# Regrouping TensorE's small products by tiling in a fused conv and mixture-of-experts block

**Profile.** The page is one execution under the profiler, slowest core; times in us unless marked ns, Lnnn a source line. Parts: engine busy times, 40 slices in busy tenths (PEclk is TensorE's granted clock), DMA queues, the critical chain, the costliest instruction groups (busy, mean ns, idle before and its releaser), DMA issues.

```text
span 1874.8 us, 41739 instructions
## 1 busy us (share of the span) xinstructions
PE 1732.0 (92%) x9209; PEld 615.5 (33%) x9209; DVE 1450.2 (77%) x4982; ACT 1212.3 (65%) x2223; POOL 890.5 (48%) x2292
## 2 busy tenths in 40 slices
PE   6999777899999999999999999999999999999999
PEld 2333223333333333333333333333333333333332
DVE  4888815887888877878788888878788788887875
ACT  5666477666666666666666666766666667555554
POOL 2444308645545455455455454454454554545410
PEclk8999858899999999999999999999999999999999
DMA  6888542211111121121212111211111211010000
GB/s 172 258 259 255 186 130 85 72 63 60 63 60 64 53 70 55 57 62 37 70 46 74 47 66 55 69 55 63 60 66 53 71 53 49 32 36 21 21 21 25
DMA packets 80633, 145.88 MB, mean 78 GB/s; under 512 B 14128, under 2 KB 71968, under 8 KB 80384
## 3 DMA queue, kind: packets, MB, share of 16 engines
q1 hardware_dynamic: 79424, 142.50, 23.7%
q10 hardware_dynamic: 960, 0.65, 0.2%
HBM read 78.43 MB, written 51.38 MB: 69 GB/s over the span
## 4 chain that ended last, share of the span: by engine, by line
PE 44%; DVE 20%; issue 20%; ACT 6%; POOL 6%; DVEq 2%; SPq 1%; POOLq 1%; DMA 0%; ACTq 0%
PE bank L744 12%; PE bank L719 9%; PE bank L646 6%; DVE hs L1184 4%; PE bank L730 4%; PE bank L740 4%; DVE oh L1220 4%; ACT hid L910 3%; DVE u L1174 3%; PE bank L682 2%; ACT sq L876 2%; PE bank L491 2%; DVEq L147 1%; DVE rl L1133 1%; PE bank L498 1%
## 5 line engine op out<-in xcount | busy, mean ns | idle before, releaser
L1184 DVE TENSOR_TENSOR hs<-bank,hid 128x448 f32<-128x448 f32 x896 | 551.8, 617 | 274.4 <-ACT hid L910 267.2
L910 ACT ACTIVATE hid<-bank,b1s 128x448 f32<-128x448 f32 x896 | 518.3, 629 | 112.7 <-PE bank L719 112.5
L719 PE MATMUL bank<-u,w1s 64*128 64x448 f32 x1792 | 459.0, 589 | 9.3 <-issue 6.8
L744 PE MATMUL bank<-hs,w2s 128*64 128x448 f32 x1792 | 436.4, 565 | 0.7 <-DVE hs L1184 0.7
L1345 POOL TENSOR_TENSOR rtz<-rt 112x8 f32<-112x8 f32 x336 | 67.0, 200 | 487.3 <-DVE rt L1165 469.6
L730 PE MATMUL bank<-ct,spread 32*128 32x448 bf16 x896 | 162.4, 357 | 65.9 <-DVE hs L1184 65.7
L719 PEld LDWEIGHTS bank<-u,w1s 64*128 64x128 f32 x1792 | 135.1, 185 | 181.6 <-issue 156.5
L1400 POOL TENSOR_TENSOR x1t<-x1t,u 128x448 f32<-128x448 f32 x112 | 127.3, 1137 | 110.5 <-DVE u L1174 110.5
L851 ACT ACTIVATE xs<-vt,par 64x448 bf16<-64x448 f32 x224 | 169.4, 756 | 15.8 <-DVE par L1089 14.3
L491 PE MATMUL bank<-vt,img_mean 128*32 128x448 f32 x448 | 149.5, 587 | 6.3 <-ACT vt L859 5.4
L646 PE MATMUL bank<-xs,cw_pass 128*64 128x448 bf16 x1344 | 154.5, 366 | 0.0
(11 more groups left out here) (133 smaller groups left out, 2868.2 us busy)
## 6 DMA issues: line engine op xcount, KB each, us to landing
v_scratch<-x1t SPq DMA_DIRECT2D x112, 224.0 KB, 2.9
out_dram<-ob SPq DMA_DIRECT2D x112, 224.0 KB, 2.0
vt<-v_scratch SPq DMA_DIRECT2D x16, 896.0 KB, 6.2
xin<-in_x_dram SPq DMA_DIRECT2D x16, 896.0 KB, 4.7
xs<-xs SPq DMA_DIRECT2D x224, 58.0 KB, 2.0
xin<-in_x_dram SPq DMA_DIRECT2D x56, 224.0 KB, 3.7
xs<-in_x_dram SPq DMA_DIRECT2D x56, 224.0 KB, 3.5
vt<-v_scratch SPq DMA_DIRECT2D x16, 672.0 KB, 4.0
```

The costliest lines, as they stand in the source:

```text
L719: pe.matmul(z_b[i][:, :CH], w1s[rows, m * 128:(m + 1) * 128], u[rows, k, :], start=True, stop=True).then_inc(z_ps, 1)
L744: mm = pe.matmul(rows[i], w2s[:, m, :], hs[:, 2 * (m % 2) + i, :], start=False, stop=(m == EP - 1))
L910: nc.scalar.activation(hid[:, 2 * (m % 2) + i, :], z_b[i][:, :CH], ACT.Gelu, bias=b1s[:, m:m + 1]).then_inc(h_done, 1)
L1184: nc.vector.tensor_tensor(hs[:, h, :], cb_b[i][:, :CH], hid[:, h, :], ALU.mult).then_inc(s_done, 1)
```

**Old kernel.**

| what | value |
|---|---|
| time, median of 3 runs | 1877.49 us (1876.69 to 1880.41) |
| the profiled execution's own time / its span | 1876.59 us / 1874.8 us |
| mean granted TensorE clock | 0.971; 1.00 from 1000 to 1400 us |
| TensorE (PE) busy | 1732.0 us, 92% |
| VectorE (DVE) busy | 1450.2 us, 77% |
| ScalarE (ACT) busy | 1212.3 us, 65% |
| GpSimd (POOL) busy | 890.5 us, 48% |
| mean DMA rate | 78 GB/s |

**Reference program.**

```python
# x: (32, 64, 56, 56) float32
def conv_ref(x, gamma, beta_bn, W, b):            # binary convolution
    xn = batchnorm(x) * gamma + beta_bn
    m = mean(abs(xn), channel); y = conv3x3(sign(xn), sign(W)) + b
    beta_map = box3x3(m)
    return relu(y * beta_map * alpha)              # alpha: mean |W| by output channel
x = x + conv_ref(ln_channel(x), ...)
t = to_tokens(x)                                   # a token for each pixel, 64 channels
t = t + moe(ln(t))                                 # 8 experts, top 2
def moe(tokens):
    out = tokens
    for e in range(8):
        h = gelu(tokens @ w1[e] + b1[e])
        out = out + combine[:, e:e + 1] * (h @ w2[e] + b2[e])
    return out
```

**Modification.**

`cs` and `ct` get 64 rows for each image in place of 32, and `spread` with them, so that `weights` has the 64-row tiling of `layer1`. GpSimd copies the routing parts to the second 32 rows, and `turn_parts` waits for that copy. `to_channels` (beta and deviation) and `turn_parts` are issued as two products side by side, each 128 rows by 64 columns or 64 columns of the turned tile, as `layer2` is. The b2 bias takes two passes of such pairs in place of three full-width products. On TensorE `weights` comes right behind `layer1`, and the others stand beside `layer2`; the turn of the sums comes behind the first `weights`, and `center2` behind `layer1` of m = 2. On ScalarE magnitude, sign and centring change places. `center2` itself stays as it is.

```diff
@@ -49,7 +49,7 @@
 HA = 3
 VA = 4
 PROW = 32
-KP = 2 * PROW
+KP = 4 * PROW
...
     spread = np.zeros((KP, EP * 128), np.float32)
-    pick = np.zeros((KP, 2, 128), np.float32)
+    pick = np.zeros((KP, 2, 2, C), np.float32)
     for i in range(2):
         for part in range(3):
             for e in range(NE):
                 o = (e // 2) * 128 + (e % 2) * C
-                spread[i * PROW + part * NE + e, o:o + C] = 1
-            pick[i * PROW + R_ROW + part, 0, i * C:(i + 1) * C] = 1
-            pick[i * PROW + B_ROW + part, 1, i * C:(i + 1) * C] = 1
+                spread[i * C + part * NE + e, o:o + C] = 1
+            pick[i * C + R_ROW + part, 0, i] = 1
+            pick[i * C + B_ROW + part, 1, i] = 1
...
-        b2s = sb("b2s", [KP, 3, 2, C], BF16)
+        b2t = sb("b2t", [KP, 3, C], BF16)
+        b2s = sb("b2s", [KP, 2, 2, C], BF16)
...
-        cs = sb("cs", [TP, 2, NT * 2, PROW], BF16)
+        cs = sb("cs", [TP, 2, NT * 2, C], BF16)
...
-        R_PICK, B_PICK = slice(EP * 128, EP * 128 + 128), slice(EP * 128 + 128, EP * 128 + 256)
+        R_PICK, B_PICK = EP * 128, EP * 128 + 2 * C
...
             def to_channels(dst, picks, rows):
 
-                return pe.matmul(dst[:, :CH], picks, rows, start=True, stop=True)
+                for i in range(2):
+                    o = picks + i * C
+                    mm = pe.matmul(dst[i * C:(i + 1) * C, :CH], spread[:, o:o + C], rows, start=True, stop=True)
+                return mm
...
                 b = (tau.r + j + COMB) % 2
-                (p, k), (e, ke) = ahead(tau, j, BPART), ahead(tau, j, COMB)
-                if p.live():
-                    pe.wait_ge(parts_ready, 7 * p.n + k + 1)
-                if e.live():
-                    pe.wait_ge(route_b, NRB * (7 * e.n + ke) + NRB)
+                pe.wait_ge(parts_ready, n + BPART + 1)
...
                 for t in range(NT):
-                    mm = pe.matmul(parts_bank(n)[0:KP, t * TP:(t + 1) * TP],
-                                   cs[:, b, 2 * t:2 * t + 2, :].rearrange("p i c -> p (i c)"), identb[0:TP, 0:TP],
-                                   start=True, stop=True)
+                    for i in range(2):
+                        mm = pe.matmul(parts_bank(n)[i * C:(i + 1) * C, t * TP:(t + 1) * TP], cs[:, b, 2 * t + i, :],
+                                       identb[0:TP, 0:TP], start=True, stop=True)
                 mm.then_inc(ct_ps, 1)
...
                 wait(pe, s_done, n)
                 for i in range(2):
-                    rows = slice(i * PROW, (i + 1) * PROW)
+                    rows = slice(i * C, (i + 1) * C)
                     pe.matmul(cb_b[i][:, :CH], spread[rows, m * 128:(m + 1) * 128], ct[rows, (e.r + k) % 2, :],
                               start=True, stop=True).then_inc(cb_ps, 1)
...
@@ -736,9 +736,9 @@
                 rows = [acc_b[i * C:(i + 1) * C, :CH] for i in range(2)]
                 if m == 0:
                     wait(pe, out_done, g)
-                    for part in range(3):
-                        pe.matmul(acc_b[:, :CH], b2s[:, part, :, :].rearrange("r i d -> r (i d)"),
-                                  ct[:, (e.r + k) % 2, :], start=(part == 0), stop=False)
+                    for q in range(2):
+                        for i in range(2):
+                            pe.matmul(rows[i], b2s[:, q, i, :], ct[:, (e.r + k) % 2, :], start=(q == 0), stop=False)
                 pe.wait_ge(s_done, 8 * g + 2 * m + 2)
                 for i in range(2):
                     mm = pe.matmul(rows[i], w2s[:, m, :], hs[:, 2 * (m % 2) + i, :], start=False, stop=(m == EP - 1))
@@ -749,6 +749,7 @@
                     e = tau.live()
                     if e:
                         layer1(tau, j, 0)
+                        weights(tau, j, 0)
                     early = filling(7 * tau.n + j)
                     if early:
                         on(tau, j, CONV, conv)
@@ -757,8 +758,6 @@
                         box_filter(tau + BOX_AHEAD, 7 * tau.n + j)
                     else:
                         turn_sums(tau, j)
-                    if e:
-                        weights(tau, j, 0)
                     on(tau, j, DONE, lambda p, k: layer2(p, k, EP - 1))
                     if boxing:
                         turn_sums(tau, j)
@@ -766,23 +765,22 @@
                         on(tau, j, CONV, conv)
                     if e:
                         layer1(tau, j, 1)
+                        weights(tau, j, 1)
                     on(tau, j, CONV, spread_beta)
                     if e:
-                        weights(tau, j, 1)
                         layer2(tau, j, 0)
+                        layer1(tau, j, 2)
+                        weights(tau, j, 2)
+                    on(tau, j, NORM, spread_rstd)
                     on(tau, j, CENT, center2)
                     if e:
-                        layer1(tau, j, 2)
-                    on(tau, j, NORM, spread_rstd)
-                    if e:
-                        weights(tau, j, 2)
                         layer2(tau, j, 1)
                     turn_parts(tau, j)
                     if e:
                         layer1(tau, j, 3)
+                        weights(tau, j, 3)
                     sums(tau, j)
                     if e:
-                        weights(tau, j, 3)
                         layer2(tau, j, 2)
...
                     on(tau, j, WEIGH, gap_tanh)
                     if e:
                         gelu(tau, j, 0)
-                    on(tau, j, SIGN, sign)
+                    on(tau, j, MAG, magnitude)
                     on(tau, j, CONV, relu)
                     if e:
                         gelu(tau, j, 1)
-                    on(tau, j, SIGN, magnitude)
-                    on(tau, j, CENT, centred)
+                    on(tau, j, SIGN, sign)
                     if e:
                         gelu(tau, j, 2)
+                    on(tau, j, CENT, centred)
                     copy_parts(tau, j)
                     if e:
                         gelu(tau, j, 3)
...
-                dve.wait_ge(b2_loaded, 16 * 6)
+                dve.wait_ge(b2_loaded, 16 * 12)
                 for part in range(3):
-                    for i in range(2):
-                        rows = slice(i * PROW, (i + 1) * PROW)
-                        own(nc.vector.tensor_copy(b2s[rows, part, i, :], b2f[rows, :]))
-                        if part < 2:
-                            own(nc.vector.tensor_tensor(b2f[rows, :], b2f[rows, :], b2s[rows, part, i, :], ALU.subtract))
+                    own(nc.vector.tensor_copy(b2t[:, part, :], b2f[:]))
+                    if part < 2:
+                        own(nc.vector.tensor_tensor(b2f[:], b2f[:], b2t[:, part, :], ALU.subtract))
+                for i in range(2):
+                    first, second = slice(i * C, i * C + PROW), slice(i * C + PROW, (i + 1) * C)
+                    for rows, q, part in ((first, 0, 0), (second, 0, 1), (first, 1, 2)):
+                        own(nc.vector.tensor_copy(b2s[rows, q, i, :], b2t[rows, part, :]))
...
                 elif n == 8:
+                    wait(dve, parts_ready, g - WEIGH + BPART)
                     wait(dve, ct_ps, g - WEIGH + BPART)
                     ins = nc.vector.tensor_copy(part[0], cc[:])
...
                 b = (tau.r + j + COMB) % 2
-                p, k = ahead(tau, j, BPART)
+                (p, k), (e, ke) = ahead(tau, j, BPART), ahead(tau, j, COMB)
                 if p.live():
                     pool.wait_ge(b_split[-1], p.n + 1)
                     wait(pool, ct_ps, n - 1 + BPART)
                     passed(pool)
-                    nc.gpsimd.tensor_copy(cs[:, b, :, B_ROW:B_ROW + 3],
-                                          bparts[:, p.r, k * NT * 2:(k + 1) * NT * 2, :]).then_inc(parts_ready, 1)
+                    last = nc.gpsimd.tensor_copy(cs[:, b, :, B_ROW:B_ROW + 3],
+                                                 bparts[:, p.r, k * NT * 2:(k + 1) * NT * 2, :])
+                if e.live():
+                    pool.wait_ge(route_b, NRB * (7 * e.n + ke) + NRB)
+                    passed(pool)
+                    last = nc.gpsimd.tensor_copy(cs[:, b, :, PROW:PROW + 3 * NE], cs[:, b, :, 0:3 * NE])
+                last.then_inc(parts_ready, 1)
```

More of the change, by code:

```diff
@@ L121, in shape_constants @@
         "k_center": center, "k_img_mean": img_mean, "k_half": half, "k_ident": ident,
-        "k_box": box, "k_spread": np.concatenate([spread, pick.reshape(KP, 2 * 128)], 1),
+        "k_box": box, "k_spread": np.concatenate([spread, pick.reshape(KP, 4 * C)], 1),
         "k_p1_pick": p1_pick.reshape(P1_ROWS, NQ * 128),
@@ L425, in _ @@
             p1_step(Pair(0, 0))
-            for i in range(2):
+            for copy in range(4):
                 for part in range(3):
-                    r = i * PROW + part * NE
+                    r = copy * PROW + part * NE
                     sp.dma_start(b2f[r:r + NE, :], b2).then_inc(b2_loaded, 16)
```

(4 more changed lines are left out.)

**After the run.** Change in run time: +1.6%.

The changed kernel takes 1909.55 us (median of 4 runs, 1907.0 to 1955.35) against 1877.68 us (1876.69 to 1880.41) before: a ratio of 1.0163 with a 95% interval of 1.0143 to 1.0183. It is slower by 1.6%. One of the four runs, that of 1955.35 us, was left out of the ratio, since its TensorE clock was 0.831 against 0.965 to 0.969 in the others. The profiled execution took 1908.88 us, its span is 1907.0 us.

What follows compares the result with a forecast made beforehand. TensorE bounds the steady part, idle only 0.79 us awaiting VectorE's last weighing. Weighing at 7.2 us and release 6.0 later give a 13.25 us slot; 0.5 us less in about 100 slots is 50 us: 1830 us, 1792 to 1872.

Steps and rivals of the forecast that it cites:

- a gain against it: On ScalarE the third GELU no longer stands behind centring's two copies: 6.6 us after the release (7.0 before), its weighing 7.2 (7.75).
- TensorE loses about 0.8 us of work a slot: On TensorE, cheaper b2 passes and six changes of tiling fewer save about 0.8 us a slot, not all gained.
- The b2 bias: On TensorE, three b2 passes take 0.67 us, start to start; two pairs take about 0.40.
- The six changes of tiling fewer: On TensorE, six changes of tiling fewer at 0.1 us each give the rest of about 0.8 us a slot.
- The turn of the sums comes behind the release and costs the path 0.5 us: On TensorE the turn (0.54 us) leaves the wait; convolution, relu and second GELU start 0.5 us later after the release.
- The third GELU starts 6.6 us after the release, its weighing (VectorE's product of the GELU with the routing weights) 7.2: On ScalarE the third GELU starts 6.6 us after the release (7.0 before), its VectorE weighing at 7.2 (7.75 before).
- The next release comes 6.0 us after that weighing: VectorE runs on from the third weighing until TensorE is released, 6.0 us later: a slot of 13.25 us.
- 0.5 us in each of about 100 full slots, and nothing else: Over the steady slots, 0.5 us less in about 100 full slots is 50 us; pass 1 is unchanged.
- The rival that was named: VectorE's and ScalarE's chain doesn't shorten, turned sums stay on the path: 0.3 us more a slot, 1908 us; slower 0.13.

**Why the prediction was wrong.**

The forecast was 1830 us, from a slot of 13.25 us in place of 13.78. The kernel took 1909.55 us, with regular slots of 13.82 to 13.95 us in the repeated body, where they were 13.68 to 13.79 before.

The main cause of the loss is where the turn of the sums stands: ahead of TensorE's wait before, behind the release now (the release is the start of the slot's first spread, which ends that wait). With it alone put back ahead of the first spread, the changed kernel fell from 1909.55 to 1809.56 us. With it alone moved behind the spread, the kernel before rose from 1878.88 to 1919.88 us. The forecast had this cost and set a gain against it that didn't come; that is the step that failed, the fourth of those below.

**TensorE loses about 0.8 us of work a slot: half of it.** TensorE's busy time in one slot fell from 12.99 us (1000.00 to 1013.78) to 12.59 (1008.39 to 1022.23), by 0.40 of the 0.8 forecast. The b2 bias saved its 0.29 us (0.67 to 0.38). The six changes of tiling fewer, put at 0.1 us each, gave little more than 0.1 together: a spread of the same tiling still starts 0.85 us after layer 1. The new tiling in the old orders saved TensorE only 0.05 us a slot (13.00 to 12.95), and that kernel took 1882.74 us against 1878.88 of the kernel before; the rest of the 0.40 came with the orders. None of it counted for the time, as it became idle time ahead of the first spread: 1.14 to 1.16 us in the changed kernel, 0.69 to 0.79 before.

**The turn of the sums comes behind the release and costs the path 0.5 us: right.** It takes 0.48 us there, and gating's product on VectorE starts 0.49 us later after the release (5.96 us in place of 5.47). It had run at the start of the same wait whose last 0.79 us stand as idle time, so moving it out filled nothing.

**The third GELU starts 6.6 us after the release, its weighing (VectorE's product of the GELU with the routing weights) 7.2: right.** The trace shows 6.55 and 7.31 us.

**The next release comes 6.0 us after that weighing: this step failed.** It took 6.6 us (1001.77 to 1008.39); in the kernel before it had been 5.94 (1011.70 to 1017.64). The 6.0 us had been read as VectorE's own work, to be carried along with its start. They are not: part of them is time in which small operations of VectorE are held until one of GpSimd's additions ends. The end of the third addition for x1 came 10.0 us after the release before the change and 10.25 after it, and TensorE was released 3.68 us behind that in both. Whatever brought the third weighing forward ahead of that end was given back, and the end itself came later, as the additions read gating's product, which the turn had delayed. So the release came 0.24 us later in place of the 0.5 us sooner that were forecast. (The forecast's terms, 7.2 and 6.0 us, make 13.2 us and not 13.25; that is no part of the miss.)

Three runs bear this out. Moving VectorE's held cast out of the stretch brought only 12 us, as another operation was held to the end of the same addition. In the kernel before with the turn moved, the third weighing started 0.9 us later than in the changed kernel, and the slot was 13.8 us all the same, with the release 3.68 us behind the addition. And in the changed kernel with two of GpSimd's three additions cut to 16 columns the cast took 0.18 us and the comparison 0.21, and the kernel took 1764.15 us.

By the Trainium skill, page "SBUF — State Buffer", section "Who interferes with whom", VectorE shares a pair of SBUF ports with GpSimd: a cast in a two-port mode blocks the other engine, or is blocked by it, for a whole instruction, and an operation with both inputs in SBUF contends with a GpSimd instruction that reads SBUF. The traces agree: the 112x64 cast took 1.12 us beside an addition in the changed kernel and 0.18 with the additions cut, and the product that reads PSUM took 0.61 us either way.

The additions also explain why the turn's place was worth 0.9 us a slot in the changed kernel and not its own 0.48: GpSimd's additions work as steps of 1.1 us. With the turn put back, the third weighing started 0.47 us sooner after the release, so the cast began within the first addition and not just behind it, and the comparison was held by the second and not by the third. TensorE was then released 2.9 us behind the third addition and no longer 3.68. This is read from the traces and not shown by a run of its own: with the additions cut, the turn's place made no difference (1764.15 us with the turn behind the first spread, 1763.65 ahead of it), as TensorE no longer waited for VectorE.

**0.5 us in each of about 100 full slots, and nothing else: a term was missing.** The body of 14 slots repeats, and at each of its four ends TensorE stood still for 3.1 to 3.6 us instead of 1.5 to 1.8; at the third end, behind 3.07 us, the granted clock was 0.52 for 6.7 us. These four slots cost 11 us of the 32. The regular slots would have made the kernel slower without them. The page "TensorE: Matmul & The Clock Gate" of the Trainium skill, section "Part 1: The HAM clock gate (the "warmup" mystery)", names the two rates, 1.2 and 2.4 GHz; the trace agrees with a clock of 0.52 and of 1.00. Why the pause itself is longer is open. Every variant with the new tiling, seven more products a slot, has at least one of these slots above 16.7 us, but one in the kernel before took 16.38. With the new tiling in the old orders three of the four pauses were 1.6 to 1.7 us and one was 3.27, so the number of products alone isn't it, and no run changed the pause alone.

**The rival that was named reached the time, not the way.** It had 1908 us, from the turned sums on the path, which is what happened, and from a chain that doesn't shorten because the second and third spreads stall ahead of centring. They had no idle time of note ahead of them in the slot shown, and the third weighing did come 0.44 us sooner; what stood in the way was GpSimd. So its nearness to the measured time is in part luck.

**What to carry to other kernels.**

Before moving work out of a wait, ask what ends the wait and whether that chain passes the place where the work will stand: here 0.48 us of work moved from inside a wait to behind it made the kernel slower, and back inside it made the same kernel 5% faster. Where a small VectorE operation takes several times its usual duration, lay GpSimd's timeline beside it before pricing the stretch as VectorE's work. A chain that runs along such holds moves in steps of the other engine's instruction, so a gain of half a microsecond ahead of it may bring nothing or twice its size.

**What the runs showed of the hardware.**

A VectorE comparison of 112x64 float32 that takes 0.21 us alone took 0.67 to 0.79 us when it began within a GpSimd addition of 128x448 (1.14 us), and ended about 0.08 us behind it; a cast of 112x64 took 0.18 alone and up to 1.14. Products of VectorE that read one operand from PSUM were not held (0.61 to 0.63 us throughout). After a pause of 3.07 us TensorE's granted clock was 0.52 over the next 6.7 us; after one of 1.50 us it stayed at 1.00. The length of the pause doesn't decide it alone: with the additions cut, the clock stayed at 1.00 over the 6.5 us behind a pause of 2.40 us, and in the new tiling with the old orders it was 0.74 behind one of 1.57.
